# Routing waits moved to their readers, and the second half's dispatch interleaved with the stores

## What was changed

On DVE the waits for `rcf` and `rcb` ahead of the attention are gone; PE waits for `rcb` where it reads it, and DVE for `rcf` at step 18 of the choice. POOL waits for `dest` in `row_targets`. The first half's dispatches go out at three for two units in place of one a unit in the first 8 units, so that the last leaves two units earlier. The first two weight copies of the expert stage go into the last quarters but one. Steps 0 to 16 of the second half's choice stand ahead of the first tile, step 17 after tile 0 and steps 18 to 23 after tile 1, and ACT's exp for it ahead of the first rows. POOL issues two dispatches of the second half and one store in turn for 16 tiles. SP issues 16 loads ahead of its wait for the end of the attention, and the 8 residual loads one by one with loads 24 to 31.

```diff
-            for i in range(8):
-                load(i)
-            sp.wait_ge(s_grr, GROUPS * UNITS)
-            sp.wait_ge(s_mur, GROUPS * T * UNITS)
-            sp.wait_ge(s_pn, GROUPS * T * UNITS)
-            for q in range(NT // SG):
-                sp.dma_start(xres[q], x_t[q]).then_inc(s_xr, 16)
-            for i in range(8, MT):
-                if i == LT - 7:
+            for i in range(MT):
+                if i == HR:
+                    sp.wait_ge(s_grr, GROUPS * UNITS)
+                    sp.wait_ge(s_mur, GROUPS * T * UNITS)
+                    sp.wait_ge(s_pn, GROUPS * T * UNITS)
+                if RING <= i < RING + NT // SG:
+                    sp.dma_start(xres[i - RING], x_t[i - RING]).then_inc(s_xr, 16)
+                if i == LT - 5:
                     fill_ends(1)
...
-                if i == 6:
+                if i == 0:
                     tile_counts(1, PS[7], GROUPS * T * UNITS)
-                if i == 8:
+                if i == 1:
                     positions(1, PS[3], PS[2], GROUPS * T * UNITS)
...
             expert = Experts(act)
+            gate_exp(1)
             x_out(0)
...
-                if i == 0:
-                    gate_exp(1)
...
             def row_targets(f):
+                pool.wait_ge(s_rc[1], 16)
...
                 if k < UNITS:
-                    return range(k, k + 1)
-                return range(2 * k - UNITS, min(2 * k - UNITS + 2, HT * KTOP))
+                    return range(k * 3 // 2, (k + 1) * 3 // 2)
+                gone = UNITS * 3 // 2 + 2 * (k - UNITS)
+                return range(gone, min(gone + 2, HT * KTOP))
...
-            pool.wait_ge(s_rc[1], 16)
             stages(pool, quarter)
...
-            for i in range(10):
-                store(i)
-            for t in range(HT):
-                for k in range(KTOP):
-                    dispatch(1, t, k)
-            for i in range(10, MT):
+            for i in range(MT):
+                if i < HT:
+                    for k in range(KTOP):
+                        dispatch(1, i, k)
                 store(i)
...
                 elif step == 18:
+                    dve.wait_ge(s_rc[0], 16)
                     dve.wait_ge(s_rp, 2 * h + 2)
...
-            for j in (0, 2):
-                dve.wait_ge(s_rc[j], 16)
+                if isinstance(i, int) and i == GROUPS * T * UNITS + SOFT + 1:
+                    dve.wait_ge(s_te, 1)
+                    dve.wait_ge(s_fw, 32)
+                    dve.wait_ge(s_s, UG * GROUPS * T * UNITS)
+                    for n in range(2):
+                        first_weights(n, expert(n))
             stages(dve, quarter)
...
-                if i < 6:
-                    for step in range(*((0, 2), (2, 5), (5, 8), (8, 11), (11, 14), (14, 17))[i]):
-                        gate_choice(1, step)
-                elif i == 8:
+                if i == 0:
                     gate_choice(1, 17)
-                elif 10 <= i < 12:
-                    for step in range(18 + (i - 10) * 3, 21 + (i - 10) * 3):
+                elif i == 1:
+                    for step in range(18, 24):
                         gate_choice(1, step)
...
-            dve.wait_ge(s_te, 1)
-            dve.wait_ge(s_fw, 32)
-            dve.wait_ge(s_s, UG * GROUPS * T * UNITS)
-            expert = Experts(dve)
-            for i in range(3):
-                first_weights(i, expert(i))
+            for step in range(17):
+                gate_choice(1, step)
+            first_weights(2, expert(2))
```

More of the change, by code:

```diff
@@ L1170, in value_rows, with first_weights @@
                                 loc[u][:, :, :], ALU.add).then_inc(s_vac, 1)
+            expert = Experts(dve)
+            def first_weights(i, e):
+                need(dve, s_up, i - 1)
+                v.tensor_copy(w1t[i % 2], w1s[:, bass.ds(e, 1), :].rearrange("p e f -> p (e f)")).then_inc(s_w1t, 1)
             def next_context(v_, n, last):
@@ L1223, in quarter @@
                 route_part(u, p, t, 2)
-            for j in (0, 2):
-                dve.wait_ge(s_rc[j], 16)
+                if isinstance(i, int) and i == GROUPS * T * UNITS + SOFT + 1:
[4 more added lines that the diff above has]
+                        first_weights(n, expert(n))
             stages(dve, quarter)
-            def first_weights(i, e):
-                need(dve, s_up, i - 1)
-                v.tensor_copy(w1t[i % 2], w1s[:, bass.ds(e, 1), :].rearrange("p e f -> p (e f)")).then_inc(s_w1t, 1)
             def first_choice(t):
```

## The computation

```python
for t in range(4):                       # attention rounds, per graph
    q, k, v = lin(x_joint, w_q), lin(x_joint, w_k) * lin(cmd, w_pk), lin(x_joint, w_v) * lin(cmd, w_pv)
    e = leaky(sum over edge types i of where(adj == i, q @ w1[i] + k @ w2[i], 0))
    message = softmax(where(adj > 0, e, -9e15)) @ v
    x_ctx = lin(concat([xc, message]), w_mu, b_mu)
y = lin(concat([x_loc, x_ctx]), w_cb, b_cb)
probs = softmax(y @ gate_w.T)            # 4096 tokens, 8 experts
topk_probs, topk_idx = top_k(probs, 2)
hidden = relu(y @ w1[e] + b1[e])         # 128 -> 512
out = hidden @ w2[e] + b2[e]             # 512 -> 128
x = x + sum over the 2 chosen of topk_probs * out
```

## Baseline

| what | value |
|---|---|
| median of three runs | 536.5 us |
| the profiled execution, its own time | 537.76 us |
| its span | 535.9 us |
| PE busy | 466.2 us (87%) |
| DVE busy | 360.3 us (67%) |
| ACT busy | 308.8 us (58%) |
| POOL busy | 231.6 us (43%) |
| PE busy from 20 to 40 us, granted clock | 9.12 us, 0.61 |
| PE busy from 400 to 430 us, granted clock | 20.82 us, 0.84 |

### One profiled run, no edit

One profiled execution on the slowest core, in us unless ns is written; L12 is line 12 of the kernel. 1 busy time (PEld: TensorE's weight loads), 2 busy tenths in 40 slices (PEclk: granted clock), 3 DMA queues, 4 the chain that ended last, 5 costly groups with the idle time before them and its releaser, 6 DMA issues.

```text
span 535.9 us, 12931 instructions
## 1 busy us (share of the span) xinstructions
PE 466.2 (87%) x3268; PEld 397.8 (74%) x3300; DVE 360.3 (67%) x1070; ACT 308.8 (58%) x1120; POOL 231.6 (43%) x553
## 2 busy tenths in 40 slices
PE   4567889999999999899999998798999399999960
PEld 4355767777777888677777776587999299999960
DVE  4257899999997899999999977154643033334635
ACT  1003557677675666567667665565666166666633
POOL 0222222222322223322366766433577777775450
PEclk9957999999999999999999999999999699999985
DMA  8930000000211110000110000163341233551217
GB/s 253 353 130 20 2 1 1 1 0 20 61 35 27 38 42 21 2 1 1 26 36 22 31 31 29 48 192 98 91 101 52 68 97 91 178 159 48 69 57 235
DMA packets 36449, 37.05 MB, mean 69 GB/s; under 512 B 5519, under 2 KB 32309, under 8 KB 36000
## 3 DMA queue, kind: packets, MB, share of 16 engines
q1 hardware_dynamic: 31232, 22.97, 15.5%
q0 software_dynamic: 4864, 9.12, 4.8%
q10 hardware_dynamic: 288, 4.19, 1.9%
HBM read 25.74 MB, written 12.62 MB: 72 GB/s over the span
## 4 chain that ended last, share of the span: by engine, by line
PE 71%; issue 6%; DMA 6%; POOL 5%; DVE 5%; SPq 4%; ACT 2%; POOLq 0%; DVEq 0%; ACTq 0%
PE ps L476 65%; POOL expert_inputs L851 3%; PE ps L565 2%; DMA rcb<-rcb_d 2%; PE ps L671 1%; SPq L458 1%; DMA wx<-expert_inputs 1%; PE ps L547 1%; ACT w1s L712 1%; SPq L440 1%; DMA expert_rows<-eqn,wx 1%; POOL loc L835 1%; DMA ad<-adj 1%; DMA w1s<-expert_rows 1%; SPq L441 1%
## 5 line engine op out<-in xcount | busy, mean ns | idle before, releaser
L712 ACT ACTIVATE eqn<-ps,b1s 128x128 f32<-128x128 f32 x312 | 89.4, 369 | 53.2 <-PE ps L476 53.2
L1151 DVE TENSOR_REDUCE sc<-ps 128x128 f32<-128x512 f32 x128 | 87.1, 681 | 9.7 <-PE ps L476 3.4
L476 PE MATMUL ps<-xt,eqn 128*128 128x128 f32 x624 | 85.4, 281 | 1.6 <-DVE eqn L1232 0.9
L476 PE MATMUL ps<-w2s,eqn 128*128 x624 | 84.3, 279 | 1.1 <-ACT eqn L712 0.7
L476 PEld LDWEIGHTS ps<-xt,eqn 128*128 128x128 f32 x624 | 76.4, 193 | 3.2 <-ACT xt L712 1.5
L476 PEld LDWEIGHTS ps<-w2s,eqn 128*128 128x128 f32 x624 | 76.7, 194 | 2.6 <-issue 2.1
L851 POOL DMA_INDIRECT expert_inputs<-pay,posi x64 | 64.4, 1006 | 25.8 <-issue 21.0
L864 POOL CAST parts<-vac 128x16 bf16<-128x16 f32 x64 | 12.7, 199 | 140.8 <-DVE vac L1169 140.8
L904 POOL DMA_INDIRECT expert_rows<-eqn,wx x54 | 53.1, 984 | 42.5 <-DVE eqn L1288 33.0
L476 PE MATMUL ps<-wx,xc 128*128 128x136 f32 x256 | 53.2, 290 | 19.3 <-POOL wx L836 16.5
L712 ACT ACTIVATE pr<-pr,nm 128x128 f32<-128x128 f32 x128 | 50.2, 394 | 19.7 <-DVE nm L1161 19.4
(11 more groups left out here) (156 smaller groups left out, 914.4 us busy)
## 6 DMA issues: line engine op xcount, KB each, us to landing
wx<-expert_inputs SPq DMA_DIRECT2D x54, 64.5 KB, 1.9
xs<-xT SPq DMA_DIRECT2D x16, 128.0 KB, 2.7
mk<-mask SPq DMA_DIRECT2D x16, 128.0 KB, 3.6
ad<-adj SPq DMA_DIRECT2D x16, 128.0 KB, 2.9
w1s<-w ACTq DMA_DIRECT2D x1, 2048.0 KB, 11.3
w2s<-w ACTq DMA_DIRECT2D x1, 2048.0 KB, 16.6
pay<-expert_rows SPq DMA_DIRECT2D x4, 512.0 KB, 6.4
w1s<-expert_rows SPq DMA_DIRECT2D x4, 512.0 KB, 5.0
```

The lines of the kernel that those rows point to most:

```text
L476: return nc.tensor.matmul(o, l, r, start=start, stop=stop, **k)
L712: return nc.scalar.activation(o, i, f, **k)
L1151: v.tensor_reduce(sc[v_ % 2][:, b, :], ps_s[b][:, :].rearrange("p (r j) -> p j r", r=TYPES), AX.X, ALU.max).then_inc(s_sm, 1)
```

## Measured

New time over old: 0.9669, so faster.

The kernel after the change takes 519.15 us (median of 4 runs, 517.62 to 519.33) against 535.86 us for the kernel before (4 runs): a ratio of 0.9669, with a 95% interval of 0.9644 to 0.9694. Timed again later it took 517.49 us against 536.77 us, a ratio of 0.9648 (0.9614 to 0.9682). The profiled execution of after took 517.62 us, with a span of 515.8 us.

The account below looks back on a forecast made before the run. The prediction held the kernel bound by the order of small dependent steps at three places, not one engine's total. It summed 536.5 - 8.4 (start) - 9.3 (between the halves) = 518.8, taken as 518.5 us, range 512 to 525.

Parts of the forecast that it names:

- The start: Ahead of DVE's first unit: the 7.38 us wait for rcb moves behind the attention; 7.4 us plus 1 us for the clock.
- The clock term: At the start: PE ran at half clock after the pause for rcb, so 1 us more is gained.
- The second half's start: Between the halves: PE's 9.18 us wait for tile 34's rows goes; 9.3 us gained, residual-load stall and later start included.
- PE's third up product: Expert stage: 17 early choice steps precede the third weight copy, so this product starts near 353.9 instead of 350.25, 3.7 us later.
- the six choice steps: Expert stage, in one gap: six more steps of the second half's choice hold PE perhaps 1.8 us.
- the time of tile 39: Second half: POOL's transfers put tile 39's transpose at 428.8 instead of 438; PE alone would be there at 425.
- The first dispatch: POOL, second half: positions stand at about 361.7 and POOL starts at 362.6, with gate values complete at 347.1.
- The pace of 1.30 us for a transfer: POOL, second half: 1.30 us each, so three transfers a tile take 3.9 us and store 15 starts near 423.9.
- The 77.9 us for PE alone: Second half: PE alone would reach tile 39 at 425, with gate values complete at 347.1.
- A store's results and the load into its buffer: Ring of row buffers: 4.9 us from a store's start to the transpose of the tile loaded into its buffer.
- The earlier dispatches of the first half: End of attention: they bring under 1 us, since the last unit's gate products, not the rows, hold PE.
- The rival that did not come: From tile 24: POOL's transfers starve loads, PE at half clock; ten slow tiles add 19 us, near 538 us; slower given 0.02.

## Looking back

### Why the prediction was right

The prediction was 518.5 us with a range of 512 to 525; 519.15 us was measured, and 517.49 us in a second timing. The main cause of the outcome is that two pauses on the path went. The first, for routing constants that the attention does not need, is worth 8.16 us: 12.87 us from the end of set-up to the first unit's values before, 4.71 after. The second is PE's 9.18 us of waiting between the halves, for the rows of expert tile 34. It was the larger part of 10.7 us: 91.98 us from the transpose of tile 0 to that of tile 39 before, 81.29 after. Each is shown by a run with one of the two undone or done alone: with the start waits alone moved these stretches are 4.71 and 91.87 us (527.11 us in all), with them alone put back 12.75 and 81.32 us (524.49 us). Both terms were forecast somewhat too small: 17.7 us together, against 20.7 us between the two profiled executions (8.16 us and 1.84 us in the first two units, 10.69 us between the halves). The gains of the medians, 16.7 and 19.3 us, lie lower, as single executions differ by several us in places that no edit touches.

**The start, forecast at 8.4 us (7.4 for the pause, 1 for the clock).** The pause of 7.38 us went whole. The clock term was too small. In the first unit, DVE's first product came to the unit's values in 3.98 us instead of 4.79. PE's products ahead of these values took 2.19 us at a granted clock of 0.50 before, and 1.20 us at 1.00 after. That level is the lower of PE's two, 1.2 of 2.4 GHz, and PE had stood idle 8.7 us before it. The Trainium skill, page "TensorE: Matmul & The Clock Gate", section "Part 1: The HAM clock gate", says that an idle PE falls to half clock; this trace agrees. In the second unit the slow clock went on: 6.66 us at 0.50 in the three traces with the pause, 4.82 to 5.82 us at 0.77 to 1.00 in the five without it, so 0.8 to 1.8 us more. The start is therefore worth 9.0 to 10.0 us in these traces, and the clock about 1.6 to 2.7 us of it, where 1 us was forecast. A run with extra products in the pause was meant to keep the clock up; they ended 4.94 us too early, the clock fell again, and the kernel took 536.71 us, so the clock was never changed alone.

**The second half's start, forecast at 9.3 us.** This term was a little too small; it measured 10.7. In the traces of before and after, the wait at tile 34 is 9.18 us of it, a wait of 1.90 us at tile 8 behind a block of eight residual loads another part, and the tiles 34 to 39, which took 11.80 us at a clock lowered by the pause and 9.65 us without it, a further 2.15 us. The later start of the first tiles takes 3.4 us back; small gaps make up the remaining 0.9 us. The steps of the forecast:

- That the early choice (17 steps of the second half's choice of experts, ahead of the first tile) would delay PE's third up product by 3.7 us was nearly right: counted from the transpose of tile 0, the transpose of tile 3 came at 8.36 us instead of 4.96, 3.4 us later. After that PE lost less than forecast to the six choice steps that stand together in one gap: 0.77 us at that gap instead of 1.8.
- POOL issues the dispatches of the second half and the stores of results. That it would set the time of tile 39, 3.8 us behind what PE alone could do, failed. The first dispatch was forecast 15.5 us after the last gate values and came after 14.1. The pace of 1.30 us for a transfer was right: 47 of them took 61.07 us, 351.57 to 412.64. PE reached tile 39 at 417.84 us, 80.4 us after the gate values, with no wait for a load left. The forecast was 81.7 us by POOL and 77.9 us by PE alone. By POOL's rows the tile could have come 80.1 us after them.
- The 77.9 us for PE alone was wrong by 2.5 us. It is what the kernel before gives when the waits at tiles 8 and 34 and the slow tiles are taken off (438.26 - 9.18 - 1.90 - 2.15 = 425.0, less 347.1 for the gate values); the delay of 3.7 us, forecast in the same sum, was left out of it. This error did no harm because the forecast took the later of the two times, and POOL's happened to be near the real one. That is luck.
- A store's results and the load into its buffer cost 4.9 us from the store's start to the transpose; with POOL's old order put back it was 4.8 us. The Trainium skill, page "DMA: Bandwidth & Descriptors", section "Anatomy of one DMA — SWDGE (gpsimd) path", gives such a transfer about 2.0 us of fixed cost; in the chain of the kernel before, the store ahead of tile 34 landed in 2.27 us, which agrees.

**What in the change made the middle gain.** The full gain needs the early choice and POOL's turn-taking together. With the turn-taking but the choice left late, the kernel took 536.05 us, no better than before, and tiles 0 to 39 took 99.17 us: no store can leave before the positions are known, and the first dispatch waited until 371.02 us. With the early choice but POOL's old order of ten stores and then 32 dispatches, it took 525.38 us and 88.24 us, with one wait of 5.34 us at tile 34. With both, tiles 0 to 39 take 81.29 us. So against the 91.98 us before, the early choice without the turns gives 3.7 us, the turns without the early choice cost 7.2 us, and both give 10.7 us; the other parts of the change were in place in all three. The forecast had taken both as one term and not said this.

**The earlier dispatches of the first half, forecast under 1 us.** The trace supports it. Load 0 went out at 329.43 us, and PE transposed tile 0 at 336.55, straight after the last unit's gate products. The transpose started 0.9 us ahead of the end of the last gate values, as against 0.8 before, so the two kept their distance. What the 16 early loads and the later residual loads are worth by themselves was not run. The waits at tile 1 (0.83 us) and tile 8 (1.90 us) are gone in every trace with the new order of loads, also in the one with the choice left late, so their going does not depend on the early choice.

**The rival that did not come.** The rows of the tiles lie in a ring of 24 buffers, so the load of tile 39 needs store 15 to be done. The rival said that three POOL transfers a tile against a tile every 1.9 us would starve this ring. It did not, because the ring was 24 tiles ahead when POOL began, and 16 turns of 3.9 us used up that lead only at its end. The margin is thin: store 15 began at 412.64, and 4.9 us later is 417.5, while PE took the tile at 417.84. With the first dispatch some 17 us later, counted from tile 0, the rival is what happens, as the kernel with the late choice shows: PE waited 13.7 us at five tiles. In that kernel eight writes that fill unused rows also stood ahead of the load of tile 34 in the queue of direct transfers, from 413.31 to 422.93 us, and made its wait as long as 9.73 us. They were not the main cause: store 15 began at 431.69, and 4.9 us later is 436.6, so the stores alone would have held tile 39 to within 1.7 us of the 438.29 at which it came.

### What to carry to other kernels

Put a wait for a constant at the instruction that reads it: seven microseconds stood ahead of the first unit for data that nothing used until far later. Where one queue carries both the release of buffers for the present work and the supply of the next, count its transfers from the moment the supply can begin: turns help only if that moment is early enough, and make things worse if it is not. When the medians of two parts do not add, cut the traces at common events: here the two stretches the edits touched repeated to 0.6 us, while the sum of the parts' medians missed the measured gain by 1.8 and 4.4 us. And when two parts of a forecast run side by side, add every delay to both before taking the later one.

### What the runs showed of the hardware that was not expected

The attention stage, whose work is the same in all eight profiled executions but for when the first half's dispatches go out, lasted from 311.2 to 317.1 us from its first values to the first tile. Apart from the second unit, these differences do not follow the edits: the two longest, 315.61 and 317.12, belong to kernels that differ from the kernel after only in later work. They lie in two places, and in both they go with the granted clock. From the first unit's values to the sixth's it took 28.8 us where the granted clock was 0.94 and 33.0 us where it was 0.74, with the other six in between. From the 39th to the 41st values it took 10.9 us at a clock of 1.00 in three executions, 12.3 to 12.5 us at 0.86 in four, and 13.55 us at 0.75 in one. The stretch between the two places lasted 153.5 to 153.9 us and the one behind them, up to the last unit's values, 97.7 to 98.1 us, in all eight. Windows of the second place in the kernel before and in the kernel with the late choice (stretch, length, busy us of PE, PEld, DVE, ACT, POOL, granted clock, DMA share, GB/s) have the same work and the same 2.0 us in which PE stands idle; only PE's busy time differs:

```profile
218.03:228.89 10.86, 8.85 (x59) 6.99 (x60) 9.82 (x33) 5.96 (x22) 3.82 (x12) 1.00 0.01 3
```

```profile
207.86:221.41 13.55, 11.59 (x59) 9.03 (x58) 9.86 (x33) 5.95 (x22) 3.82 (x12) 0.75 0.01 2
```

Why the clock falls there in one execution and not in the other is not shown. The time to the end of set-up ran from 17.28 to 19.81 us. A difference of 3 us between two single executions of this kernel is therefore no evidence on its own.

Eight fill writes of 64.5 KB, one after another on SP's queue, held it 9.6 to 10.8 us, about 1.2 to 1.3 us each, in all eight executions. The load behind them goes out only when they are issued: in the kernel with the late choice they ended at 422.93 us and the load of tile 34 went at 423.69, although the store that frees its buffer had begun at 412.44.
